# Mixture-of-experts tail of a transformer block: expert tiles of 256 rows, first layer with stationary weights, unrolled

**Profiler page.** The page is one execution under the profiler, slowest core; times in us unless marked ns, Lnnn a source line. Parts: engine busy times, 40 slices in busy tenths (PEclk is TensorE's granted clock), DMA queues, the critical chain, the costliest instruction groups (busy, mean ns, idle before and its releaser), DMA issues.

```text
span 903.6 us, 20823 instructions
## 1 busy us (share of the span) xinstructions
PE 749.0 (83%) x7525; PEld 630.3 (70%) x7526; DVE 527.8 (58%) x1538; ACT 452.0 (50%) x857; POOL 243.3 (27%) x286
## 2 busy tenths in 40 slices
PE   3889989889978988997898899797878996799920
PEld 2768778777867866786786688676667785687820
DVE  4566757566755756675575757557643454344435
ACT  5455584357538436653843665363235352344425
POOL 2000121313132131322213122220254444233456
PEclk9899999799989989998998999898999998899965
DMA  6600000000000000000000000000111122511145
GB/s 181 211 25 1 4 22 25 25 25 13 19 19 25 25 26 25 13 22 20 21 25 25 13 1 26 25 1 12 61 51 42 37 67 62 147 54 53 53 131 162
DMA packets 47272, 40.61 MB, mean 45 GB/s; under 512 B 5424, under 2 KB 42032, under 8 KB 47056
## 3 DMA queue, kind: packets, MB, share of 16 engines
q1 hardware_dynamic: 36368, 26.52, 10.1%
q0 software_dynamic: 4544, 9.73, 3.3%
q10 hardware_dynamic: 6272, 3.16, 1.3%
HBM read 24.93 MB, written 14.45 MB: 44 GB/s over the span
## 4 chain that ended last, share of the span: by engine, by line
PE 62%; DVE 12%; ACT 11%; issue 7%; DMA 2%; POOL 2%; another core or an unknown queue 1%; ACTq 1%; DVEq 1%; POOLq 0%; SPq 0%
PE banks_sc L512 8%; PE banks_o L504 7%; PE banks_o L661 6%; PE bank_u L399 5%; PE banks_o L495 4%; ACT work L815 3%; PE bank_q L387 3%; DVE work L1098 3%; ACT work L813 2%; PE bank_q L388 2%; PE bank_q L389 2%; PE bank_u L488 2%; DVE work L991 2%; PE bank_k L387 2%; PE bank_k L389 2%
## 5 line engine op out<-in xcount | busy, mean ns | idle before, releaser
L744 ACT ACTIVATE work<-bank_u 128x512 f32<-128x512 f32 x64 | 38.2, 597 | 196.3 <-PE bank_u L399 196.3
L1508 POOL DMA_INDIRECT expert_results<-work x72 | 69.2, 961 | 124.4 <-ACT work L907 119.2
L504 PE MATMUL banks_o<-state,work 64*128 64x65 f32 x768 | 66.2, 290 | 37.7 <-DVE state L1139 23.0
L1437 POOL DMA_INDIRECT routed_rows<-routed,slot x64 | 62.3, 973 | 127.2 <-DVE slot L1094 109.8
L661 PE MATMUL banks_o<-w,work 128*128 x576 | 80.4, 284 | 9.3 <-DVE work L1319 7.0
L512 PE MATMUL banks_sc<-work 64*128 64x128 f32 x1024 | 83.7, 299 | 5.0 <-issue 2.5
L504 PEld LDWEIGHTS banks_o<-state,work 64*128 64x128 f32 x768 | 53.6, 195 | 48.1 <-DVE state L1139 27.4
L1098 DVE SCALAR_TENSOR_TENSOR work<-bank_q,work 128x512 f32<-128x512 f32 x64 | 44.0, 688 | 72.2 <-ACT work L809 72.2
L661 PEld LDWEIGHTS banks_o<-w,work 128*128 128x128 f32 x576 | 73.1, 199 | 11.8 <-issue 11.4
L1114 DVE TENSOR_TENSOR work<-banks_sc,causal 128x1024 f32<-128x1024 f32 x64 | 77.8, 1216 | 5.8 <-PE banks_sc L512 5.7
L512 PEld LDWEIGHTS banks_sc<-work 64*128 64x128 f32 x1024 | 72.5, 204 | 8.5 <-issue 6.1
(11 more groups left out here) (264 smaller groups left out, 1832.9 us busy)
## 6 DMA issues: line engine op xcount, KB each, us to landing
work<-routed_rows SPq DMA_DIRECT2D x74, 66.0 KB
work<-in_L_attn_x SPq DMA_DIRECT2D x16, 256.0 KB, 2.9
v_aug<-expert_results SPq DMA_DIRECT2D x8, 512.0 KB, 4.6
stage<-in_L_ffn_w SPq DMA_DIRECT2D x8, 256.0 KB, 2.6
b_rows<-in_L_ffn_b SPq DMA_DIRECT2D x1, 2048.0 KB, 15.7
moe_input<-routed SPq DMA_DIRECT2D x8, 256.0 KB
work<-moe_input ACTq DMA_DIRECT2D x8, 256.0 KB
out<-work SPq DMA_DIRECT2D x8, 256.0 KB, 2.3
```

Source lines behind the costliest of these rows:

```text
L504: mm = pe.matmul((bkG, bkH)[h][:, blk(c, DV1)], qT[cur][hs, blk(c)], state[hs, c - 1, :], start=False, stop=(c == CH - 1))
L1437: pool.indirect_dma_start(rows_d, bass.IndirectOffsetOnAxis(slot[:, k, c:c + 1], 0), routed[:, c, k, :], None).then_inc(sct, 16)
L1508: pool.indirect_dma_start(res_d, bass.IndirectOffsetOnAxis(xg[k][:, D:D + 1].bitcast(U32), 0), yw[k], None).then_inc(res_st[k], 16)
```

**Timings so far.**

| | us |
|---|---|
| median of 3 runs | 903.04 (901.11 to 908.62) |
| profiled execution, its own time | 905.41 |
| its span in the trace | 903.6 |
| first bias of an expert tile (DVE) starts | 648.21 |
| last second layer of an early tile (PE) ends | 774.63 |
| first matmul of a late tile's first layer (PE) starts | 779.23 |
| last second layer of a late tile (PE) ends | 864.81 |

**Reference program.**

```python
def _L0_ffn_ref(x, gate_w, gate_b, w1, b1, w2, b2):     # x: 4096 tokens x 128
    gate = jax.nn.softmax(xf @ gate_w + gate_b)
    topv, topi = jax.lax.top_k(gate, 2)
    topv = topv / topv.sum(-1, keepdims=True)
    combine = (jax.nn.one_hot(topi, 8) * topv[..., None]).sum(1)
    for e in range(8):                                  # w1[e]: 128x512, w2[e]: 512x128
        h = jax.nn.relu(xf @ w1[e] + b1[e])
        out += (h @ w2[e] + b2[e]) * combine[:, e:e+1]
x = _layernorm(x + attention_block(x))
x = _layernorm(x + _L0_ffn_ref(x, ...))
```

**Modification.** A tile has 256 rows, and there are 39, of which 16 are early and 23 late. In the first layer the weights are stationary (128x128 blocks, four of them, three matmuls of 256 columns for each) and the rows move, so that the hidden values come out with the hidden index on the partitions; the four transposes of the hidden rows are gone. Bias and relu are one instruction for each block of 128 hidden values, two blocks on ACT, two on DVE. Ahead of each tile ACT and DVE copy the low and the high half of its expert's weights (128x512 each) into a fixed buffer. The ring of loaded tiles has four places for eight, the outputs of the first layer one set of two banks for two sets, those of the second layer two banks for one. The second layer's eight f32 matmuls, the second bias, the weighing and two scatters are done per tile of 256 rows. The split of the gelu's output in the tail moves from ACT and POOL to DVE, and the tail's steps stand at other tile numbers (0 to 13 for 0 to 33). The late tiles are unrolled.

```diff
-TILES = 72
-RING = 8
-EARLY = 40
+WIDE = 2 * P
+TILES = 39
+RING = 4
+EARLY = 16
...PE
-                pe.matmul(out, a[0][:, :], w1[0][:, bass.ds(e * F, F)], start=True, stop=False)
-                pe.matmul(out, a[1][:, :], w1[0][:, bass.ds(e * F, F)], start=False, stop=False)
-                pe.matmul(out, a[0][:, :], w1[1][:, bass.ds(e * F, F)], start=False, stop=True).then_inc(l1_mm, 1)
-            def hidden_t(t, n):
-                pe.wait_ge(hb_sb, t + 1)
-                for f in range(NF):
-                    mm = pe.transpose(M[n % 2][:, blk(f)], hb[n % 2][:, blk(f)], ident[:, :])
+            def layer1(t):
+                pe.wait_ge(w1_now_hi, t + 1)
+                pe.wait_ge(w1_now_lo, t + 1)
+                pe.wait_ge(xt_lo, t + 1)
+                a = xT[t % 2]
+                for f in range(NF):
+                    if t >= 1 and f % HALF == 0:
+                        pe.wait_ge((ht_a, ht_v)[f // HALF], t)
+                    out = L[f // 2][:, blk(f % 2, WIDE)]
+                    split3(out, w1_now[t % 2], blk(f), a, slice(0, WIDE)).then_inc(l1_mm, 1)
+            def layer2(t, e):
+                for k in range(2):
+                    for f in range(NF):
+                        mm = pe.matmul(Y[t % 2][:, blk(k)], hTe[t % 2][:, f, blk(k)],
+                                       w2[:, bass.ds(e * F + f * D, D)], start=(f == 0), stop=(f == NF - 1))
+            for t in range(EARLY, TILES):
+                rows_t(t + 2); layer1(t + 1); layer2(t, e[t])
...ACT
+            def hidden_relu(t, e):
+                act.wait_ge(l1_mm, NF * t + HALF)
+                for f in range(HALF):
+                    ins = act.activation(hTe[t % 2][:, f, :], L[0][:, f * WIDE:(f + 1) * WIDE], ACT.Relu,
+                                         bias=b1_cols[:, bass.ds(e * NF + f, 1)])
+            def w1_stage(t, e):
+                copy(w1_now[t % 2][1][:, :], w1[1][:, bass.ds(e * F, F)]).then_inc(w1_now_lo, 1)
+            for t in range(EARLY, TILES):
+                rows_hi(t + 2); hidden_relu(t + 1, e[t + 1]); w1_stage(t + 2, e[t + 2]); weigh(t)
...DVE
-                dve.tensor_tensor(hb[k % 2], L[k % 2][:, :], b1_rows[:, bass.ds(e * F, F)], ALU.add).then_inc(hb_sb, 1)
+            def w1_stage(t, e):
+                dve.tensor_copy(w1_now[t % 2][0][:, :], w1[0][:, bass.ds(e * F, F)]).then_inc(w1_now_hi, 1)
+            def hidden_relu(t, e):
+                dve.wait_ge(l1_mm, NF * (t + 1))
+                for f in range(HALF, NF):
+                    ins = dve.tensor_scalar(hTe[t % 2][:, f, :], L[1][:, (f - HALF) * WIDE:(f - HALF + 1) * WIDE],
+                                            b1_cols[:, bass.ds(e * NF + f, 1)], 0.0, ALU.add, ALU.max)
+            for t in range(EARLY, TILES):
+                rows_lo(t + 2); hidden_relu(t + 1, e[t + 1]); w1_stage(t + 2, e[t + 2]); bias2(t, e[t])
```

More of the change, by code:

```diff
@@ L42 @@
 EPS_DEN = 1e-6
-REGION = TOKENS + P
-DUMMY = 10
+WIDE = 2 * P
+REGION = TOKENS + WIDE
+PAIR_ROWS = 2 * TOKENS
 ROW = 132
-TILES = 72
-RING = 8
-EARLY = 40
-AHEAD = 2
-PAIR_ROWS = 2 * TOKENS
+TILES = 39
+RING = 4
+EARLY = 16
+DUMMY = TILES - PAIR_ROWS // WIDE
 PAD_DEST = PAIR_ROWS
-DUMMY_DEST = PAD_DEST + E * P
+DUMMY_DEST = PAD_DEST + E * WIDE
 ZBUF = 4
 WORK = 19
-RESULTS = DUMMY_DEST + E * P
+RESULTS = DUMMY_DEST + E * WIDE
 TWO_ROWS = 2 * T * (B - 2)
@@ L82, in build @@
         w2 = sb("w2", [P, E * F])
-        b1_rows = sb("b1_rows", [P, E * F])
+        b1_cols = sb("b1_cols", [P, E * NF])
+        w1_now = [[sb(f"w1_now{n}_{k}", [P, F], F32R) for k in ("hi", "lo")] for n in range(2)]
         stage = sb("stage", [P, 2, F])
@@ L128, in build @@
         h32 = take(T)
-        g32 = [take(T) for _ in range(2)]
+        g32 = [take(T)]
         behind = spot[0]
+        g32 = g32 + [take(T)]
         x1_flat = take(T)
@@ L136, in build @@
         g32 = g32 + [colT, x1_flat]
-        pads = take(E * ROW, behind).rearrange("p (e w) -> p e w", e=E)
-        assert EARLY * P <= TWO_ROWS - E * P
-        xg = [take(ROW, 8 * T if n == 0 else None) for n in range(RING)]
+        pads = take(2 * E * ROW, behind).rearrange("p (e k w) -> p e k w", e=E, k=2)
+        assert EARLY * WIDE <= TWO_ROWS - E * (WIDE - 1)
+        xg = [take(2 * ROW, 8 * T if n == 0 else None).rearrange("p (k w) -> p k w", k=2) for n in range(RING)]
         ring_end = spot[0]
[L143 to L150, removed]
+        MS = TOKENS // WIDE
+        gt32 = take(E * MS).rearrange("p (e m) -> p e m", e=E)
+        REST = TILES - EARLY
+        le = take(max(EARLY, REST) * E, ring_end).rearrange("p (t e) -> p t e", e=E)
+        assert spot[0] <= 11 * T
+        hTe = [take(NF * WIDE, 0 if n == 0 else None).rearrange("p (f r) -> p f r", f=NF) for n in range(2)]
+        yb = [take(2 * D).rearrange("p (k d) -> p k d", k=2) for _ in range(2)]
+        yw = [take(2 * D).rearrange("p (k d) -> p k d", k=2) for _ in range(RING)]
         assert spot[0] <= 8 * T
@@ L160, in build @@
         zs = [chunks(take(T)) for _ in range(2)]
-        xT = [[sb(f"xT{n}_{k}", [P, P], F32R) for k in ("hi", "lo")] for n in range(2)]
+        xT = [[sb(f"xT{n}_{k}", [P, WIDE], F32R) for k in ("hi", "lo")] for n in range(2)]
         stats = [sb(f"stats{n}", [P, CH, 6]) for n in range(3)]
@@ L189, in build @@
         one_e = sb("one_e", [P, E])
[L190 to L195, removed]
+        m32 = sb("m32", [P, MS])
+        tidx = sb("tidx", [P, TILES])
+        en = sb("en", [P, TILES])
+        cx = sb("cx", [P, TILES])
+        tile_e = sb("tile_e", [P, TILES], I32)
+        tile_r = sb("tile_r", [P, TILES], I32)
         padi = sb("padi", [P, E], U32)
         pcol = sb("pcol", [P, 1])
-        padf = sb("padf", [P, 2 * E])
+        padf = sb("padf", [P, 2 * E, 2])
         rs_c = [sb(f"rs_c{n}", [P, CH]) for n in range(2)]
@@ L247, in build @@
         res_st = [sem(f"res_st{n}") for n in range(RING)]
-        xt_mm, l1_mm, ht_mm, l2_mm, xt_hi, xt_lo, hb_sb, ht_a, yb_sb, yw_sb = (
-            sem(n) for n in ("xt_mm", "l1_mm", "ht_mm", "l2_mm", "xt_hi", "xt_lo", "hb_sb", "ht_a", "yb_sb",
-                             "yw_sb"))
+        xt_mm, l1_mm, l2_mm, xt_hi, xt_lo, w1_now_hi, w1_now_lo, ht_a, ht_v, yb_sb, yw_sb = (
+            sem(n) for n in ("xt_mm", "l1_mm", "l2_mm", "xt_hi", "xt_lo", "w1_now_hi", "w1_now_lo", "ht_a", "ht_v", "yb_sb", "yw_sb"))
         ld_x3 = sem("ld_x3")
@@ L260, in x_of @@
             return x_d[bass.ds(b, 1), :, :].rearrange("o (c p) d -> p (o c) d", p=P)
-        CST_ALL = 15
+        CST_ALL = 14
         PLAN_EARLY = 17
         PLAN_DONE = PLAN_EARLY + 18
+        HALF = NF // 2
         TP_STEPS = 4
@@ L334, in _ @@
             for t in range(EARLY):
[L335 removed]
+                load_tile(t)
                 if t == RING - 1:
@@ L344, in _ @@
             for e in range(E):
-                at = sp.value_load(padi[0:1, e:e + 1], min_val=0, max_val=E * REGION - P)
-                sp.dma_start(rows_d[bass.ds(at, P), :], pads[:, e, :]).then_inc(pad_st, 16)
+                at = sp.value_load(padi[0:1, e:e + 1], min_val=0, max_val=E * REGION - WIDE)
+                sp.dma_start(rows_d[bass.ds(at, WIDE), :].rearrange("(p k) w -> p k w", k=2),
+                             pads[:, e, :, :]).then_inc(pad_st, 16)
             sp.wait_ge(sct, 16 * 2 * CH * B)
             sp.wait_ge(pad_st, 16 * E)
-            sp.wait_ge(dmy_st, 32)
+            sp.wait_ge(dmy_st, 16)
+            for t in range(EARLY, TILES):
+                load_tile(t)
             for n in range(RING):
[L351 to L360, removed]
+                sp.wait_ge(res_st[n], 32 * len(range(n, TILES, RING)))
             def load_group(i):
@@ L617, in _ @@
                     step(b, p)
-            X, L, M, Y, R, S = bank[0], bank[2:4], bank[4:6], bank[6], bank[1], bank[7]
+            X, L, Y, R, S = bank[0], bank[2:4], bank[5:7], bank[1], bank[7]
             def expert(t):
[L624 to L637, removed]
@@ new lines, in rows_t @@
+            def rows_t(t):
+                n = t % RING
+                if t >= 1:
+                    pe.wait_ge(xt_lo, t)
+                pe.wait_ge(ld_xg[n], 16 * (t // RING + 1))
+                for k in range(2):
+                    mm = pe.transpose(X[:, blk(k)], xg[n][:, k, 0:D], ident[:, :])
+                mm.then_inc(xt_mm, 1)
+            def layer1(t):
+                pe.wait_ge(w1_now_hi, t + 1)
+                pe.wait_ge(w1_now_lo, t + 1)
+                pe.wait_ge(xt_lo, t + 1)
+                a = xT[t % 2]
+                for f in range(NF):
+                    if t >= 1 and f % HALF == 0:
+                        pe.wait_ge((ht_a, ht_v)[f // HALF], t)
+                    out = L[f // 2][:, blk(f % 2, WIDE)]
+                    split3(out, w1_now[t % 2], blk(f), a, slice(0, WIDE)).then_inc(l1_mm, 1)
@@ L663, in layer2 @@
+            def layer2(t, e):
+                if t >= 2:
+                    pe.wait_ge(yb_sb, t - 1)
```

(269 more changed lines are left out.)

55 lines of the change are left out of this document (24 added, 31 removed).

**Predicted.** The prediction took TensorE (3.4 us) and, above it, the ScalarE and VectorE relay (3.65 us per wide tile) as bounds. About 23 us saved early and nothing won late summed to about 20 us gained: 884 us, between 866 and 903.

**After the run.** New time over old: 1.079, so slower.

The changed kernel takes 977.92 us (median of 10 runs) against 906.41 us of the kernel before (10 runs): a ratio of 1.079, with a 95% interval of 1.076 to 1.083. It is slower, and far outside the range.

A forecast was written before the change was run, and what follows sets the result against it.

The forecast's parts named there:

- TensorE's work: Late tiles: hidden transposes gone, 0.88 us less per 256 rows, leaving TensorE about 3.4 us per wide tile.
- the relay of ScalarE and VectorE: Wide tiles: the two engines pass each tile around in program order, 3.4 us, or 3.65 us with hand-overs.
- the early stage: 16 early tiles take 58 us where 40 took about 91; tail work 45 us for some 35; about 23 saved.
- The sentence on the other side: Strongest way to slower: one first-layer bank set and shared weight copies cost 4.5 us per tile, about 916 us; slower 0.09.
- Turning the first layer around: First layer: twelve matmuls of 256 columns hold as many columns as six of 512, and weight loads should hide.
- The single steps of ScalarE and VectorE: Estimates per wide tile: VectorE step 0.42 us, two weighings 0.8, high half 0.37, two relus 0.9, weight copy 0.5.
- The gap before the late tiles: Between early and late tiles: the gap was to stay near its length, as was the end.

**Why the prediction was wrong.**

**The main cause.** The changed kernel is slower because its ring of loaded tiles (the buffers into which the rows of coming tiles are loaded) has four places where the kernel before had eight. A place is filled again only after the results of its old tile have landed, and TensorE asks for rows two tiles ahead, in front of an earlier tile's second layer; so two tiles share a round of 13.9 us, and TensorE waited 63.6 us for rows among the tiles, where the kernel before shows no such wait. With eight places and nothing else changed the kernel took 898.23 us instead of 977.92, with five 902.98 us, three tiles to a round; and the kernel before with four places for eight took 1,400.48 us. Eight places for four took 22.8 us off the early tiles and 61.0 us off the late ones, and the gap between them grew by 6.5 us.

**The step that failed.** The prediction gave each wide tile (256 rows) 3.65 us: the larger of TensorE's work and the relay of ScalarE and VectorE. The smaller ring stood in the diff, and the prediction has no term for the waits of the load: load, two layers, bias, weighing, scatter, landing, next load. The late tiles took 154.0 us, 6.7 us each, where 87 us was forecast (23 at 3.65 us, and 3 us to fill): 67 of the 94 us between the 884 us forecast and the 977.92 us measured. Most of the rest is the early stage, which saved 11.9 us for 23, and the gap between the stages, 13.0 us longer. The pieces were partly in the trace of before: a scatter of 0.96 us on GpSimd, 2.3 us of work a tile. What was missing was the division of a whole round by the number of tiles that may be under way. The landing of the scatter and of the load, 2.23 and 1.93 us in the chain of the changed kernel, could have been set in as an estimate: the Trainium skill, "DMA: Bandwidth & Descriptors", under "Where the ~2 µs actually goes", gives about 2 us as the fixed cost of a DMA, most of it until the write is confirmed. The two durations here agree with the 2 us; no run splits them.

**The sentence on the other side** named a ring of waits, but the one through the shared banks and weight copies, at 4.5 us a tile and 916 us. That ring is not what slowed the changed kernel, whose late tiles took 6.7 us each. It is not free either: with eight places and the same banks, copies and relus, eleven of twenty steps from tile to tile took 3.4 us, but in eight of the other nine TensorE waited for VectorE's copy of the weights, and the mean was 4.0 us, between the 3.65 us of the forecast and the 4.5 us of this sentence.

**What held.** TensorE's work for a wide tile was put at 3.4 us, and with eight places tile follows tile after 3.38 us at full clock where nothing interrupts, against 4.54 us for two narrow ones. Turning the first layer around keeps its cost: twelve matmuls of 256 columns start about 0.12 us apart, with their weight loads hidden. The single steps of ScalarE and VectorE came out close to the estimates (0.42 us for a VectorE step, 0.39 us for a weighing, 0.48 us for a relu); the relay of 3.65 us was no upper bound, as the mean of 4.0 us shows.

**The gap before the late tiles** was said to stay near its length. It grew from 4.6 to 17.6 us, and to 24.1 us with eight places. With eight places the plan of the late tiles is ready 3.4 us before the last early tile's second layer ends (in the kernel before 11.6 us, in the changed kernel 10.3 us), so there is less early work to hide behind. The eight stores of padding rows, now of 256 rows each, take 14.6 us to issue where they took 8.7 us. Time lines of the padding stores and the loads after them, the kernel before:

```profile
763.76 8.67 SPq L346 DMA_DIRECT2D routed_rows<-work  x8
775.17 4.78 SPq L329 DMA_DIRECT2D work<-routed_rows  x5
```

and with eight places:

```profile
738.14 14.59 SPq L354 DMA_DIRECT2D routed_rows<-work  x8
749.11 0.76 DVE L1333 TENSOR_TENSOR work<-banks_o,stage 128x256 f32<-128x256 f32 x2 [11.54 <-remote]
755.24 3.97 SPq L336 DMA_DIRECT2D work<-routed_rows  x4
```

A part of the gap is ScalarE's order of work. The kernel before takes the high half of the first late tiles ahead of ScalarE's eight loads of saved rows (`moe_input`); the changed kernel issues these loads, and copies two tiles' weights, first. From the first transposes of a late tile to its first layer 2.0 us passed before, and 5.3 us in the changed kernel and with eight places. Lines of the kernel before:

```profile
777.23 0.30 PE L637 MATMUL bank_q<-ident,work 128*128 128x128 f32 x1 [2.59 <-DMA work<-routed_rows]
777.62 0.28 ACT L744 ACTIVATE xT_hi<-bank_q 128x128 fp32r<-128x128 f32 x1 [2.05 <-issue]
```

and with eight places:

```profile
754.30 5.35 ACTq L938 DMA_DIRECT2D work<-moe_input  x8
758.68 0.66 PE L636 MATMUL bank_q<-ident,work 128*128 128x128 f32 x2 [18.81 <-DMA work<-routed_rows]
762.19 0.36 ACT L728 ACTIVATE xT_hi<-bank_q 128x256 fp32r<-128x256 f32 x1
```

All this is read from the traces and not tested. The longer gap accounts for most of why the change with a deep enough ring gains only 0.6% (ratio 0.994): against the kernel before, the last early tile ends 34.8 us sooner, the gap is 19.5 us longer, the late tiles take 93.0 us for 85.6, and the end is 2.4 us longer; in sum the spans differ by 5.5 us. The 23 late tiles at 3.4 us would take 78 us; the waits for VectorE's copies of weights, one of them 3.25 us long, make up a part of the rest.

**What to carry to other kernels.**

Where a buffer's refill waits for the result of its old content, divide the whole round (load, work, store, landing) by the number of pieces that may be in it, and compare that with the work of one piece. The number is the places less those that the slowest engine asks for ahead of the work that frees them: here 4 - 2 = 2, and before 8 - 3 = 5. Larger pieces with fewer places keep the bytes but not the cover, and a kernel in whose trace a ring does not show may be close to it: an estimated 2.1 us against 2.27 us here.

**What the runs showed that was not expected.**

Between early and late tiles of the kernel with eight places VectorE stood idle for 11.54 us with no releaser that the profile could name, while the padding stores were being issued; with five places it was 11.27 us. In the changed kernel, in the same stretch, SyncE's steps between two padding stores came about 0.7 us apart. What held them is open; no run tried it.
